# Relative values of an attention block: value table held in the array, masked and folded on chip instead of sorted through DRAM

### What is the reference?

```python
idx = jnp.clip(pos[None, :] - pos[:, None], -20, 20) + 20
rk2, rv2 = rel_k[idx], rel_v[idx]                    # (256, 256, 8)
attn1 = jnp.einsum('bhqd,bhkd->bhqk', q, k)          # 16 heads of 8
attn2 = jnp.einsum('bhqd,qkd->bhqk', q, rk2)
attn = softmax((attn1 + attn2) / sqrt(8))
w1 = jnp.einsum('bhqk,bhkd->bhqd', attn, v)
w2 = jnp.einsum('bhqk,qkd->bhqd', attn, rv2)
out = (w1 + w2) @ Wo.T + bo
```

### Which lines change?

**Relative values.** `relative` now comes in 8 pieces of two blocks of each query half. The table is the weight operand (64 columns), pT moves (128 columns), and the two query halves take the two column halves of the array, so that the result lies with (query, feature) in 64 partitions for each half and (head, query) in the columns. VectorE multiplies it with a mask that keeps each partition's own query (`rvm`, four operations an example) where ScalarE copied before. `weigh` adds at its end 16 matmuls of 64 rows whose weights `fold` sum the 8 queries and put feature d in column d, so the relative values are added to the weighted values in PSUM. `rvs`, `relo`, `d_rv` and `relative_out` go, and with them eleven DMAs an example.

**With it.** `divide` divides each half by itself straight from PSUM. `moments` uses `bn_aggr`. The tanh and the product after it are taken for two chunks at a time, seven times instead of thirteen. `x1` has two buffers; `y` shares xl's and `lsum` lmx's. All five lists have new positions; the walk through them is otherwise the same (DRIFT is 0).

```diff
-PREPARE_AT = [-337, -315, -287, -256, -179, -62, 15]
-ATTENTION = (counted("scores", QUADS) + counted("turn", HALVES) + counted("relative", HALVES) + counted("keep_rv", RTC // 4)
+PREPARE_AT = [-356, -327, -277, -190, -88, -25, -16]
+ATTENTION = (counted("scores", QUADS) + counted("turn", HALVES) + counted("relative", QUADS) + counted("keep_rv", RTC // 4)
              + once("values", "residual") + [("weigh", 0), ("weigh", 1), ("back", 0), ("back", 1), ("divide", 0), ("divide", 1)]
              + once("turn_out", "project_out"))
-ATTENTION_AT = [0, 60, 120, 180, 240, 300, 360, 420, 41, 65, 93, 109, 168, 184, 194, 254, 257, 281, 347, 358, 406, 428, 438,
-                454, 70, 129, 155, 184, 202, 232, 258, 273, 319, 345, 375, 395, 429, 444, 463, 466, 188, 296, 404, 468, 213,
-                74, 485, 501, 528, 543, 537, 548, 553, 579]
+ATTENTION_AT = [0, 60, 120, 180, 240, 300, 360, 420, 51, 97, 116, 123, 156, 164, 207, 223, 270, 292, 321, 340, 398, 410, 439,
+                444, 121, 136, 200, 246, 315, 380, 441, 448, 137, 273, 390, 456, 99, 58, 462, 483, 531, 546, 533, 548, 564,
+                584]
 FEED = (once("norm1", "root1", "scale1", "turn1", "down", "up")
...
            ("soft_sum", 0), ("mix", 0), ("mix", 1), ("mix_sum", 0), ("mix", 2), ("mix_sum", 1), ("mix", 3), ("mix_sum", 2),
            ("mix_sum", 3), ("mix_scale", 0)]
         + once("turn_mix", "out1", "root2", "scale2", "turn2", "gate", "gate_norm") + counted("experts", NP))
-FEED_AT = [589, 609, 611, 639, 652, 660, 663, 667, 670, 674, 680, 682, 685, 690, 690, 695, 701, 704, 714, 723, 723, 733,
-           734, 736, 736, 749, 761, 767, 768, 827, 852, 877, 905, 926, 973, 1005]
+FEED_AT = [589, 597, 601, 610, 631, 640, 648, 651, 653, 662, 702, 705, 705, 715, 715, 725, 736, 739, 748, 761, 764, 772,
+           794, 803, 817, 821, 823, 825, 830, 870, 889, 902, 905, 923, 932, 950]
 SECOND = (once("norm3", "scale3", "turn3", "qkv3", "sum3")
           + [("taylor", 0), ("taylor", 1), ("weigh3", 0), ("keep3", 0), ("taylor", 2), ("taylor", 3), ("weigh3", 1), ("keep3", 1)]
           + once("back3", "divide3", "turn_o3", "out3", "norm4", "scale4", "turn4"))
-SECOND_AT = [1031, 1044, 1076, 1147, 1153, 1164, 1169, 1175, 1176, 1196, 1206, 1214, 1215, 1215, 1215, 1218, 1218, 1224,
-             1246, 1252]
+SECOND_AT = [967, 1042, 1070, 1085, 1120, 1126, 1145, 1172, 1176, 1195, 1227, 1254, 1254, 1262, 1263, 1285, 1295, 1301,
+             1304, 1309]
 LATE = once("route", "rank") + counted("chunk", NCH + 2) + once("turn_rw") + counted("join", 1 + NP) + once("store")
-LATE_AT = [1282, 1307, 1308, 1350, 1396, 1419, 1443, 1454, 1470, 1492, 1511, 1546, 1552, 1591, 1613, 1617, 1621, 1644,
-           1650, 1676, 1688, 1697, 1727, 1743]
+LATE_AT = [1348, 1358, 1360, 1391, 1404, 1417, 1425, 1442, 1456, 1515, 1547, 1563, 1571, 1593, 1613, 1636, 1663, 1664,
+           1697, 1725, 1752, 1777, 1785, 1815]
...
-        rvs = sb("rvs", P, RT, QI * D0)
-        relo = sb("relo", P, C, E)
+        rvm = sb("rvm", P, RTC, P)
+        own_query = sb("own_query", P, QI)
+        fold = sb("fold", P, MT)
...
-                elif name == "keep_rv":
-                    act.wait_ge(*raised(rv_ps, t, n + 1))
-                    act.wait_ge(*raised(rv_out, t, 0))
-                    act.activation(view(rvs, n * S, [[RTC * QI * D0, C], [1, S]]), b_rv[:], copy).then_inc(rv_kept[0], 1)
...
-                    if 1 <= n <= NCH:
-                        act.wait_ge(*raised(u_ready, t, n))
-                        act.wait_ge(*raised(hid_ready, t, n - 2))
-                        act.activation(ht[:, (n - 1) % 2], hu[:, n - 1], ACT.Tanh).then_inc(tanh_ready[0], 1)
+                    if 2 <= n < NCH and n % 2 == 0 or n == NCH:
+                        k = (n - 1) // 2
+                        m = min(2, NCH - 2 * k)
+                        act.wait_ge(*raised(u_ready, t, 2 * k + m))
+                        act.wait_ge(*raised(hid_ready, t, k))
+                        act.activation(ht[:, 0:m], hu[:, 2 * k:2 * k + m], ACT.Tanh).then_inc(tanh_ready[0], 1)
...
+                v.tensor_reduce(fold[:, 0:D0], view(w, W_AT["ident"][0], [[1, D0], [D0, P // D0]]), AX_X, ALU.add)
+                v.tensor_copy(own_query[:], view(half_mask, QI - 1, [[-1, QI]]))
...
-                v.tensor_tensor(mv[:], st[:, :, 1:3], st[:, :, 4:6], ALU.add)
-                v.tensor_tensor(st[:, :, 0], st[:, :, 1], st[:, :, 4], ALU.subtract).then_inc(steps[0], 1)
+                for c in range(C):
+                    a = v.bn_aggr(mv[:, c], st[:, c])
+                a.then_inc(steps[0], 1)
                 dve.wait_ge(*raised(steps, t, 2))
-                v.tensor_scalar(mv[:, :, 0], mv[:, :, 0], 0.5, None, ALU.mult)
-                v.scalar_tensor_tensor(st[:, :, 3], st[:, :, 0], E / 4, st[:, :, 0], ALU.mult, ALU.mult).then_inc(steps[0], 1)
-                dve.wait_ge(*raised(steps, t, 3))
-                v.tensor_tensor(mv[:, :, 1], mv[:, :, 1], st[:, :, 3], ALU.add).then_inc(steps[0], 1)
-                dve.wait_ge(*raised(steps, t, 4))
-                return v.tensor_scalar(ve, mv[:, :, 1], 1 / E, LN_EPS, ALU.mult, ALU.add)
+                return v.tensor_scalar(ve, mv[:, :, 1], LN_EPS, None, ALU.add)
...
+                elif name == "keep_rv":
+                    dve.wait_ge(*raised(rv_ps, t, n + 1))
+                    dve.wait_ge(*raised(o_ps, t, 0))
+                    v.tensor_tensor(view(rvm, n * 4 * P, [[QI, 4 * H0], [1, QI]]), view(b_rv, 0, [[QI, 4 * H0], [1, QI]]),
+                                    view(own_query, 0, [[0, 4 * H0], [1, QI]]), ALU.mult).then_inc(rv_kept[0], 1)
                 elif name == "divide":
                     dve.wait_ge(*raised(back_ps, t, n + 1))
-                    dve.wait_ge(*raised(on_ready, t, 0))
-                    v.reciprocal(rden[:, n], view(b_o, D0, [[MT, H0]]))
-                    dve.wait_ge(*raised(relo_in, t, 16 * 3))
+                    v.reciprocal(rden[:, n], view(b_o, D0, [[MT, H0]])).then_inc(den_ready[0], 1)
+                    dve.wait_ge(*raised(den_ready, t, n + 1))
+                    dve.wait_ge(*raised(onT_ps, t, 0))
                     v.tensor_tensor(view(on, n * E, [[D0, H0], [1, D0]]), view(b_o, 0, [[MT, H0], [1, D0]]),
-                                    view(relo, n * E, [[D0, H0], [1, D0]]), ALU.add).then_inc(o_steps[0], 1)
-                    if n == C - 1:
-                        dve.wait_ge(*raised(o_steps, t, C))
-                        dve.wait_ge(*raised(onT_ps, t, 0))
-                        v.tensor_tensor(view(on, 0, [[E, C], [D0, H0], [1, D0]]), view(on, 0, [[E, C], [D0, H0], [1, D0]]),
-                                        view(rden, 0, [[H0, C], [1, H0], [0, D0]]), ALU.mult).then_inc(on_ready[0], 1)
+                                    view(rden, n * H0, [[1, H0], [0, D0]]), ALU.mult).then_inc(on_ready[0], 1)
                 elif name == "project_out":
                     dve.wait_ge(*raised(wo_ps, t, 1))
                     dve.wait_ge(*raised(xres_ready, t, 1))
-                    dve.wait_ge(*raised(x1_sum, t, 0))
-                    v.tensor_tensor(x1[:], b_o[:, 0:C * E].rearrange("p (c e) -> p c e", c=C), xres[:], ALU.add).then_inc(x1_ready[0], 1)
+                    dve.wait_ge(*raised(x1_sum, t - 1, 0))
+                    v.tensor_tensor(x1[:, t % 2], b_o[:, 0:C * E].rearrange("p (c e) -> p c e", c=C), xres[:], ALU.add).then_inc(x1_ready[0], 1)
...
-                    if n >= 2:
-                        dve.wait_ge(*raised(tanh_ready, t, n - 1))
-                        v.scalar_tensor_tensor(hu[:, n - 2], ht[:, n % 2], 1.0, hu[:, n - 2], ALU.add, ALU.mult).then_inc(hid_ready[0], 1)
+                    if n >= 3 and n % 2 == 1 or n == NCH + 1:
+                        k = (n - 2) // 2
+                        m = min(2, NCH - 2 * k)
+                        dve.wait_ge(*raised(tanh_ready, t, k + 1))
+                        v.scalar_tensor_tensor(hu[:, 2 * k:2 * k + m], ht[:, 0:m], 1.0, hu[:, 2 * k:2 * k + m],
+                                               ALU.add, ALU.mult).then_inc(hid_ready[0], 1)
...
-            def relative_values(t, x):
-                s, c = divmod(x, C)
-                pe.wait_ge(*raised(pT_ready, t, x + 1))
-                if x % 4 == 0:
-                    pe.wait_ge(*raised(rv_kept, t, x // 4))
-                if t == 0 and x == 0:
+            def relative_values(t, s):
+                pe.wait_ge(*raised(pT_ready, t, C * (s + 1)))
+                if s % 2 == 0:
+                    pe.wait_ge(*raised(rv_kept, t, s // 2))
+                if t == 0 and s == 0:
                     pe.wait_ge(tables_ready[0], 3)
+                n = QI * D0
                 for j in range(2):
-                    i = c * RTC + 2 * s + j
-                    at = (c * 4 + i % 4) * QI * D0
-                    n = QI * D0 * (2 if i % 4 < 3 else 1)
-                    v0 = S - QI - i % RTC * QI - TV0
```

(29 more changed lines are left out.)

76 lines of the change are left out of this document (31 added, 45 removed).

### What did one profiled run look like?

How to read it: one execution, slowest core, us unless ns; L and a number is a source line. 1 busy time by engine, 2 the same in 40 slices (tenths; PEclk the granted TensorE clock), 3 DMA queues, 4 the chain that set the end, 5 groups by cost and what they waited for, 6 DMA issues and landing times.

```text
span 819.6 us, 16984 instructions
## 1 busy us (share of the span) xinstructions
PE 671.8 (82%) x6432; PEld 532.3 (65%) x6432; DVE 567.0 (69%) x1482; ACT 393.2 (48%) x953; POOL 153.0 (19%) x179
## 2 busy tenths in 40 slices
PE   2377772887799899989998999889998995877886
PEld 1256651775587678767886688668876773656655
DVE  3122178458876997699769985998589857787174
ACT  1164333544565556555556555665565453324241
POOL 2311120412040205030403041202221102011000
PEclk9998885999799999999999999999999999699799
DMA  2701100110011001100110011001100010000000
GB/s 69 253 2 14 14 7 0 15 16 7 1 15 15 7 1 21 15 7 2 20 15 8 1 20 16 8 1 21 15 1 2 8 14 0 2 7 0 1 8 6
DMA packets 75958, 13.45 MB, mean 16 GB/s; under 512 B 69851, under 2 KB 74981, under 8 KB 75749
## 3 DMA queue, kind: packets, MB, share of 16 engines
q1 hardware_dynamic: 75314, 10.84, 7.4%
q0 software_dynamic: 384, 1.05, 0.4%
q10 hardware_dynamic: 180, 0.48, 0.2%
HBM read 8.95 MB, written 3.16 MB: 15 GB/s over the span
## 4 chain that ended last, share of the span: by engine, by line
PE 39%; issue 34%; DVE 12%; ACT 6%; POOL 3%; SPq 3%; DMA 2%; POOLq 0%; ACTq 0%
PE bank L1026 5%; PE bank L1047 4%; PE bank L1224 4%; PE bank L1065 3%; PE bank L1225 3%; PE bank L1145 3%; DVE nmx L725 2%; PE bank L1089 2%; PE bank L1036 2%; ACT pm L451 2%; POOL q3h L602 2%; PE bank L1178 1%; SPq L373 1%; SPq L349 1%; PE bank L965 1%
## 5 line engine op out<-in xcount | busy, mean ns | idle before, releaser
L451 ACT ACTIVATE pm<-bank,nmx 128x256 f32<-128x256 f32 x256 | 100.5, 475 | 126.3 <-DVE nmx L725 126.3
L725 DVE TENSOR_REDUCE nmx<-bank 128x2 f32<-128x512 f32 x128 | 82.3, 684 | 72.7 <-PE bank L1036 72.6
L1047 PE MATMUL bank<-w,pm 128*128 128x128 f32 x512 | 84.5, 291 | 29.6 <-ACT pT L459 24.4
L1026 PE MATMUL bank<-kT,qbd 64*64 64x256 f32 x1024 | 90.7, 417 | 13.2 <-issue 12.9
L459 ACT ACTIVATE pT<-bank 128x512 f32<-128x512 f32 x128 | 77.2, 603 | 38.1 <-PE bank L1047 37.9
L1047 PEld LDWEIGHTS bank<-w,pm 128*128 128x128 f32 x512 | 63.7, 151 | 42.7 <-ACT pm L451 30.5
L934 DVE SCALAR_TENSOR_TENSOR hu<-bank,w,ha 128x256 f32<-128x256 f32 x104 | 50.1, 482 | 53.3 <-ACT ha L516 52.9
L1065 PE MATMUL bank<-tv,pT 128*128 128x128 f32 (+1 forms) x512 | 84.7, 284 | 0.0
L1065 PEld LDWEIGHTS bank<-tv,pT 128*128 128x128 f32 x512 | 75.0, 202 | 3.5 <-issue 2.1
L516 ACT ACTIVATE ha<-bank,w 128x256 f32<-128x256 f32 x104 | 49.7, 478 | 55.1 <-PE bank L1225 54.2
L1224 PE MATMUL bank<-xfT,w 128*128 128x256 f32 x208 | 66.6, 402 | 8.5 <-DVE hu L934 8.5
(11 more groups left out here) (210 smaller groups left out, 1337.4 us busy)
## 6 DMA issues: line engine op xcount, KB each, us to landing
w<-wpack_dram SPq DMA_DIRECT2D x1, 3944.0 KB, 13.1
xin<-x_in_dram SPq DMA_DIRECT2D x8, 128.0 KB, 2.1
d_qdh<-qdh SPq DMA_DIRECT2D x8, 128.0 KB, 1.8
qc<-d_qdh SPq DMA_DIRECT2D x16, 64.0 KB, 3.9
d_rv<-rvs SPq DMA_DIRECT2D x64, 16.0 KB, 2.2
out_dram<-xo POOLq DMA_DIRECT2D x8, 128.0 KB, 2.3
tv<-d_ev SPq DMA_DIRECT2D x1, 736.0 KB, 4.6
w<-wpack_dram SPq DMA_DIRECT2D x1, 513.0 KB, 5.5
```

Source lines behind the costliest of these rows:

```text
L451: a = act.activation(pm[:, s % 2, c, j], b_s[c][:, j * S:(j + 1) * S], exp, bias=nmx[:, i:i + 1])
L725: v.tensor_reduce(nmx[:, i:i + 2], b_s[c][:].rearrange("p (j k) -> p j k", j=2), AX_X, ALU.max, negate=True).then_inc(max_ready[0], 1)
L1026: mm(b_s[c][cols:cols + P // 2, j * S:(j + 1) * S], qbd[rows:rows + P // 2, i], kT[rows:rows + P // 2, t % 2, u], start=True, stop=False, ...
L1047: a = nc.tensor.transpose(b_t[:, (j * 2 + kc) * P:(j * 2 + kc + 1) * P], chunk(pm[:, s % 2, c, j], kc), ident)
```

### What were the times without the change?

| | |
|---|---|
| median of three runs | 813.42 us |
| the profiled execution, and its span | 821.41 us, 819.6 us |
| TensorE (PE) busy | 671.8 us (82%) |
| VectorE (DVE) busy | 567.0 us (69%) |
| ScalarE (ACT) busy | 393.2 us (48%) |
| GpSimd (POOL) busy | 153.0 us (19%) |
| granted TensorE clock, mean over the span | 0.937 |
| DMA | 13.45 MB, 16 GB/s |

### What was expected?

TensorE, busy 77.9 of 84.0 us, was taken as the steady bound. Per example 0.9 - 4.0 + 0.5 = -2.6; five examples -13, ends -5 and -2.5: -20.5 from 821.4 gives 800.9, median forecast 793, range 777 to 818.

### Faster or slower?

Change in run time: -3.9%.

The kernel after takes **782.72 us** (median of four runs, 782.37 to 784.73), the kernel before 815.05 beside it (812.59 to 817.56). The ratio is 0.9608 [0.957 to 0.9647]: 3.9% faster. The forecast was 793, range 777 to 818; the sign is right and the gain is 32 us, not 20.5.

The account below looks back on a forecast made before the run.

Parts of the forecast that it names:

- the order: New lists on TensorE: 3.3 us less idle per example, -4.0 with fewer restarts, 0.5 us left for waits behind VectorE's queue.
- the form: Relative values with table stationary, mask, fold and division by halves: +0.9 us of TensorE per example.
- the riders: Tanh pairs (-1.3 us) and bn_aggr norms (-1.6 us) on VectorE per example: nothing on the steady path.
- the ends: Fill and drain: -5 us from exposed DRAM waits, -2.5 us from shorter norms and chunk pairs in the drain.
- Relative values, fold, shape changes: TensorE per example: relative values -3.1 us, fold +1.8, twelve more tile-shape changes at 0.18 +2.2; sum +0.9.
- the named waits: Seven steady TensorE waits on evictions of groups standing too close ahead, 4.4 us; new close pairs give some back, net -3.3.
- VectorE and ScalarE: VectorE -0.5 us per example, ScalarE only loses work; nothing on the path, with 14 us of VectorE idle.
- rival D: Fill gains too: a 13.3 us TensorE wait for pT goes because scores 4 precedes mix 0; 780 us, chance 0.11.
- A: Order brings nothing, TensorE waits come back elsewhere because VectorE is busy: 813 us, with half the gain 803; chance 0.22.
- B: The two query halves' matmuls don't run together on TensorE: +3.6 us per example, 822 us; chance 0.07.
- C: Slower: masks queue on VectorE behind softmax maxima or sums and TensorE waits for them: 838 us; chance 0.10.
- The offset of 8 us: Profiled execution, 821.4 us, stood 8.0 above the median of 813.4; taken off 800.9 to forecast the median at 793.

Follow-up runs that it names:

- e5: Kernel after, with both query halves' relative values in the same column half of the array, so they cannot run side by side: 800.87 us.
- e1: Kernel before with only the five new order lists, relative values still through DRAM: 793.97 us, ratio 0.9739.
- e3: Kernel after with tanh and its product one chunk at a time and norms in six small steps: 792.52 us, ratio 0.9722.
- e4: Kernel before with the new lists, tanh pairs and bn_aggr, keeping relative values through DRAM and the old division: 782.09 us, ratio 0.9587.
- e11: Kernel after with norms again in six small steps, tanh pairs kept: 792.76 us, ratio 0.9715.
- e7: Kernel before with a constant row for the relative values in the division, no wait for DRAM, all DMAs kept: 809.92 us, ratio 0.9956.
- e12: Kernel before with one list number changed, scores 4 at 214 instead of 240, ahead of mix 0: 817.99 us, ratio 1.0024.
- e8: Kernel before with only the new relative values, mask, fold and division; old lists, single-chunk tanh, six-step norms: 836.44 us, ratio 1.0273.
- e2: Kernel after with the five old order lists, each relative piece at the later position of its old pair: 845.05 us, ratio 1.0347.
- e10: Kernel after with relative pieces carried out two at a time, at the position of the second: 804.49 us, ratio 0.9875.

### Why was the prediction right, point by point?

The sign and the range held, with a gain of 32 us for the 20.5 forecast. The steady period held too (81.7 for 81.4), but by errors that cancel: the order gave 1.3 us of its 3.5, the form cost 0.1 to 0.5 instead of 0.9, and the riders, taken as nothing, gave 0.9 to 1.3. That part is luck, and it is luck too that the ends, low by 14 us, left the time inside the range.

- **Relative values, fold, shape changes (+0.9 us an example): near in its parts, high in the sum.** 4.8 us taken for the pairs, and e5 paid 2.6 of the 3.6 us for running them one after another; the fold's 1.8 is 1.5 in the time; a change of shape is 0.15, not 0.18. Between like kernels (e1 to e3, e4 to after) the form adds 0.2 and 0.3 us to TensorE's busy time and costs 0.5 and 0.1 us of the interval. A change counted 12 times at 0.15 instead of 0.18 explains 0.4 of the difference at most. The prediction's "by itself does not relieve TensorE" stands.
- **The fold and the sequencer.** 32 passes in 1.01 us are 32 ns each on the mean. The Trainium skill (TensorE: Matmul & The Clock Gate, "Wait — 56ns, not 53.3ns?") has about 62 ns of sequencer per matmul with hardware decode off; by this trace, as by the row of L1089, no such bound holds in this kernel. Its other figure there, that starts never come closer than some 25 ns, doesn't hold between column tiles: the two rows of 329.82 and 329.83 are 10 ns apart.
- **The order (−3.5 net of restarts and queue): the mis-sized step.** e1 measures −1.3 us, 0.8 of it busy time (the restarts, as priced) and 0.5 idle time, where I had 3.3 less 0.5. Of the named waits, in the kernel after, those on squares, `hb`, `hu`, `v` and `hh` went and that on `q3h` shrank by 0.1, but I had let three small ones come, 1.1 us together. Of these out1 came as taken, 0.5. But weigh3 waits 1.1 us for its square, where I had +0.3, turn_out (L951) waits 0.4, and in e1 the wait for `k` grew as well. From before to after TensorE's idle time fell by 1.4 us, and 0.8 of that came with the riders (e1 to e4: 5.7 to 4.9). It was the new waits that were counted too low.
- **"VectorE and ScalarE ... nothing on the path while it has 14 us of idle": failed.** The norm's three steps less are worth 10 us (e11), 0.5 us in each steady interval. Idle time over the stretch isn't cover for a link of a chain. The tanh pairs gave 0.8 us in each steady interval and nothing in the total, and the drain's chunks kept their 2.2 us a pair (I had 6 x −0.2).
- **Ends (−5 and −2.5): failed, low by 14 us.** The DRAM part is 3.6 us (e7), in the old lists. What I left out is that new lists rearrange the fill as well. By the medians some 14 us of the ends come with the order alone (e1), an estimated 5 of them with the clock (0.947 to 0.959). The spans of before and e1 give 15.6 before the third x1, but the profiled execution of before is slow there by itself: e12, one number away from it, is 7.2 us shorter up to that point and no faster in its median. In the prediction the fill had been left to rival D, at one wait.
- **Rivals.** A (the order brings nothing) fell in the total by e1, but its mechanism, waits that come back at another place, is what the steady part shows. B fell by e5. C didn't happen in the kernel after, since no mask is waited for, but it is real one list away (e8, e2): my reading is that the forecast was saved by the positions and not by VectorE's room. D was right in its size (780) and wrong in its cause (e12).
- **The offset of 8 us** between the profiled execution and the median was taken off rightly; by the line through the 40 executions a little over half of it goes with the clock (0.937 against 0.9465 is 3.7 of the 6.4 us above the later median).

**Still open**: why merging the relative pieces makes the period 1.5 us longer and the way to the third x1 14 us (e10, by the two profiled executions, whose clocks of 0.951 and 0.963 are an estimated 5 us of it); where the steady gain of the tanh pairs is lost; and how much of the fill's gain in e1 is waits and how much the clock that the waits had lowered, since the two come together in every run.
